# Transposes two blocks ahead of the value products, and two drains behind each ScalarE pass

## What was changed

TensorE transposes block j + 2 ahead of the product of block j, where it was block j + 1. ScalarE drains two transposed blocks behind each of the two excess passes and each of the four counting passes; before, it drained one behind each counting pass and none behind the excess passes. The first three blocks are drained ahead of the passes as before, and what is left over behind them.

```diff
                 if p < NG:
-                    excess(p, 3)
-                    excess(p, 2)
-                    for i in range(GU):
-                        count_above(p, i)
-                        for j in turns[3 + i:4 + i]:
+                    for i in range(GU + 2):
+                        if i < 2:
+                            excess(p, 3 - i)
+                        else:
+                            count_above(p, i - 2)
+                        for j in turns[3 + 2 * i:5 + 2 * i]:
                             drain_turn(p - 1, j)
                 if p >= 1:
-                    for j in turns[7 if p < NG else 3:]:
+                    for j in turns[15 if p < NG else 3:]:
                         drain_turn(p - 1, j)
                     drain_rest(p - 1)
...
             def values(k):
                 t = k // 4
-                turn(k, 0)
+
+                def step(j):
+                    if j <= t:
+                        turn(k, j)
+                    elif j == t + 1:
+                        turn_memory(k)
+
+                step(0)
+                step(1)
                 for j in range(t + 1):
-                    if j < t:
-                        turn(k, j + 1)
-                    else:
-                        turn_memory(k)
+                    step(j + 2)
                     product(k, j)
```

## What the kernel has to compute

```python
dots = jnp.einsum('bhid,bhjd->bhij', q, k) * SCALE
dots = jnp.einsum('bhij,hk->bkij', dots, pre_proj)
causal = jnp.triu(jnp.ones((n, j), bool), j - n + 1)
dots = jnp.where(causal, NEG_INF, dots)
topk_vals = jax.lax.top_k(dots, K)[0]          # K = 64
thresh = topk_vals[..., -1:]
dots = jnp.where(dots < thresh, NEG_INF, dots)
attn = jax.nn.softmax(dots, axis=-1)
out = jnp.einsum('bhij,bhjd->bhid', attn, v)
```

## Where the time went without the edit

| quantity | value |
|---|---|
| time, median of 3 runs | 2820.38 us (2819.96 to 2825.53) |
| profiled execution | 2827.31 us, span 2825.4 us |
| TensorE matmul busy | 2227.3 us, 79% |
| VectorE busy | 2221.3 us, 79% |
| ScalarE busy | 1570.8 us, 56% |
| GpSimd busy | 563.0 us, 20% |
| mean granted TensorE clock | 0.888 of full speed |

### Its profile

One profiled execution on the slowest core, in us unless ns is written; L12 is line 12 of the kernel. 1 busy time (PEld: TensorE's weight loads), 2 busy tenths in 40 slices (PEclk: granted clock), 3 DMA queues, 4 the chain that ended last, 5 costly groups with the idle time before them and its releaser, 6 DMA issues.

```text
span 2825.4 us, 34844 instructions
## 1 busy us (share of the span) xinstructions
PE 2227.3 (79%) x10182; PEld 1302.3 (46%) x10182; DVE 2221.3 (79%) x8987; ACT 1570.8 (56%) x2335; POOL 563.0 (20%) x427
## 2 busy tenths in 40 slices
PE   6599546677787668888888888898957888973997
PEld 2555333334444334455444445455434444542664
DVE  2504599999999989999999999888888878755445
ACT  1121234555666557777777777777737767661221
POOL 0000012222223222232222223223111312320000
PEclk7699667778989889999999999999978999986999
DMA  2000000000000000000000000000000000001000
GB/s 64 1 1 1 15 1 1 1 1 1 1 1 1 0 1 1 1 1 1 1 1 1 1 1 1 1 1 1 1 0 1 1 1 1 1 16 53 1 1 15
DMA packets 18021, 13.65 MB, mean 5 GB/s; under 512 B 6924, under 2 KB 15766, under 8 KB 17814
## 3 DMA queue, kind: packets, MB, share of 16 engines
q1 hardware_dynamic: 13776, 8.92, 1.2%
q10 hardware_dynamic: 4038, 2.37, 0.3%
HBM read 9.19 MB, written 2.10 MB: 4 GB/s over the span
## 4 chain that ended last, share of the span: by engine, by line
PE 45%; DVE 30%; ACT 17%; issue 6%; DVEq 2%; ACTq 1%; POOL 0%; POOLq 0%
PE bank L906 11%; PE bank L874 9%; DVE cand L1190 8%; ACT signs L591 5%; PE bank L890 5%; PE bank L986 4%; ACT R L614 3%; ACT R L564 3%; DVE W L1222 3%; DVE W L1221 3%; PE bank L891 3%; ACT R L607 2%; DVE F L1263 2%; PE bank L994 2%; PE bank L790 1%
## 5 line engine op out<-in xcount | busy, mean ns | idle before, releaser
L906 PE MATMUL bank<-WP,Y 128*128 128x512 f32 x1088 | 645.6, 679 | 168.0 <-ACT WP L621 166.2
L874 PE MATMUL bank<-hT,qT 128*128 128x512 f32 (+3 forms) x1280 | 564.9, 578 | 144.2 <-ACT R L564 96.2
L1190 DVE MAX8 cand<-R 128x8 f32<-128x12 f32 (+15 forms) x4096 | 666.9, 221 | 7.9 <-ACT R L564 7.4
L431 POOL TENSOR_TENSOR X<-R,X 128x144 f32<-128x144 f32 (+15 forms) x64 | 164.3, 2568 | 1934.0 <-ACT X L607 1934.0
L621 ACT ACTIVATE WP<-bank 128x512 f32<-128x512 f32 x544 | 320.9, 593 | 259.3 <-PE bank L891 249.0
L890 PE MATMUL bank<-ident,R 128*128 128x128 f32 x2176 | 446.2, 288 | 14.9 <-ACT R L614 14.9
L874 PEld LDWEIGHTS bank<-hT,qT 128*128 128x128 f32 x1280 | 237.7, 205 | 392.4 <-issue 185.9
L891 PE MATMUL bank<-nidentb,F 128*128 128x128 bf16 x2176 | 416.0, 226 | 0.0
L890 PEld LDWEIGHTS bank<-ident,R 128*128 128x128 f32 x2176 | 320.2, 147 | 154.6 <-issue 110.6
L564 ACT ACTIVATE R<-bank 128x1024 f32<-128x1024 f32 (+7 forms) x384 | 290.3, 773 | 156.5 <-PE bank L874 92.7
L614 ACT ACTIVATE R<-R,negm 128x144 f32<-128x144 f32 (+15 forms) x256 | 309.9, 1213 | 100.3 <-DVEq L1347 100.3
(11 more groups left out here) (239 smaller groups left out, 2720.3 us busy)
## 6 DMA issues: line engine op xcount, KB each, us to landing
out<-X SPq DMA_DIRECT2D x2, 1024.0 KB, 5.1
R<-in_L_attn_Wkv ACTq DMA_DIRECT2D x2, 512.0 KB, 8.4
R<-in_L_ffn_gate_w SPq DMA_DIRECT2D x1, 1024.0 KB, 6.4
R<-in_L_ffn_up_w SPq DMA_DIRECT2D x1, 1024.0 KB, 9.4
R<-in_L_attn_Wq ACTq DMA_DIRECT2D x1, 512.0 KB, 6.5
WP<-in_L_attn_Wo ACTq DMA_DIRECT2D x1, 512.0 KB, 11.1
R<-in_L_ffn_wi SPq DMA_DIRECT2D x1, 256.0 KB
R<-in_L_ffn_wo SPq DMA_DIRECT2D x1, 256.0 KB
```

The source lines that it names most:

```text
L431: pool.tensor_tensor(OV[i - 2][:, 0:n], S[:, k % NS, i, 0:n], OV[i - 2][:, 0:n], ALU.subtract)\
L874: last = pe.matmul(to, qT[:, k % 2, i, :], hT[:, a:b], start=True, stop=b < n, skip_group_check=True)
L906: pe.matmul(bank[6], Y[:, j, :], PT[:, (blocks_before(k) + j) % 4, :], start=(j == 0), stop=(j == k // 4))\
L1190: mark(dve.max(cand[:, :, c, i], lists(S[:, k % NS, i, 0:n], n, c)))
```

## A guess before measuring

VectorE was taken to set the pace where groups have many key blocks. Its waits of 119.8 us less 48 us of new waits gave 72 us; two thirds, 48 us, were kept: 2772 us, between 2745 and 2803.

## Measured

Change in run time: -1.8%.

The kernel takes 2772.36 us with the change (median of four runs, 2769.78 to 2775.27), against 2822.95 us before on the same chip (2819.96 to 2828.59): a ratio of 0.9817, with a 95% interval of 0.9801 to 0.9833, or 50.6 us less.

A forecast was written before the change was run, and what follows sets the result against it.

The forecast's parts named there:

- the last transposed block earlier by 4 to 5 us: In a late group of the third layer, draining among ScalarE's passes ends the last transposed block some 4 to 5 us earlier.
- both of VectorE's waits, 119.8 us: Masks' and reciprocal's waits: 45.9 and 18.3 us in the last eight groups, 31.4 and 24.2 us in some sixteen before; mostly gone.
- the price is paid in later counts: Seven drains of about 0.6 us end a late group's last count about 4.1 us later; VectorE has 2.4 us to spare.
- The price's size, 48 us: New VectorE waits: 2 us in the last 15 groups, 1 us in ten middle ones, 0.5 us in sixteen earlier ones.
- VectorE sets the pace in the late groups: In third-layer head groups with many key blocks, VectorE sets the pace, yet stands idle twice in each late group.
- Two thirds of the sum of 72 us: Of 119.8 less 48 us, two thirds kept, 48 us, as ScalarE's and TensorE's chains are nearly as long as VectorE's.
- The way to the other side, 2860 us: Drains wait for TensorE inside the passes, counts come 5 us late in 35 groups; slower by over 0.2%, chance 0.08.

## Looking back

### Why the prediction came out right, and where its steps did not

The main cause of the 50.6 us: in the wide groups TensorE now transposes the group before while ScalarE makes its six passes (two excess passes and the four that count for VectorE's threshold), instead of after them, because ScalarE drains two transposed blocks to SBUF behind each pass and so gives TensorE its banks back. In one group of 15 blocks the time from the first pass to the last drained block fell from 25.2 to 18.7 us, by 6.5 us; the distance from one threshold to the next, mean of the four groups of that width, fell from 50.38 to 43.87 us, by 6.5 us as well. With ScalarE's drains moved alone and TensorE's order left, such a group already gains 5.9 us; with TensorE's order alone, 0.9 us. Groups with 12 blocks and more gained 68.3 us in all.

The granted clock explains little of it. Before the change it fell to 0.50 of full speed, the lower of its two levels, twice in the group of 15 blocks, behind stretches of 3.47 and 1.64 us in which TensorE stood idle; with the change it stayed at 1.00 there. But the first fall lies beside ScalarE's passes, which TensorE did not hold up, and from the last drained block to the next group's first pass, where the second lies, the time fell only from 26.4 to 25.7 us.

- The forecast had the last transposed block earlier by 4 to 5 us in a late group, and both of VectorE's waits, 119.8 us (the masks' for the last transposed block, the reciprocal's for the heads), mostly gone: right, and somewhat more. The masks' wait fell from 77.3 to 0.2 us, the reciprocal's in the later 24 groups from 42.5 to 2.7 us.
- That the price is paid in later counts, for which VectorE then waits: right.
- The price's size, 48 us: this term of the sum was mis-sized, at half of what it measured. The wait for counts rose from 9.1 to 103.4 us, by 94.3 us. For the last eight groups the forecast's 2 us each was right (15.0 us in all); the 17 groups ahead of them waited 52.4 us where it had about 24 us, and the 31 groups ahead of those 36.0 us where it had 8 us. Seven more drains and 2.4 us of spare time were read from one group of 15 blocks. In a group of 9 blocks only 0.8 us was to spare, and the counts ended 3.3 us later with three more drains, which waited 1.3 us for TensorE between the passes; the forecast had no such waits. Groups with 7 to 11 blocks, which had hardly a wait to lose, became 0.6 to 1.5 us longer each, 23.7 us in all. Where two drains behind each pass were kept only for 12 blocks and more, the kernel took 2741.05 us, 31.3 us less.
- That VectorE sets the pace in the late groups: this step failed for the widest. There the loop through TensorE and ScalarE set it: passes, transposes, scores, exponentials. When the masks were written in two halves in the kernel before, the first as soon as half of the blocks were transposed, their wait fell from 77.3 to 32.2 us and the time by 3.6 us only, with 18.8 us of added work on VectorE; a group of 15 blocks kept its 50.2 us. The profile's chain of work that ended last goes through such a group of the kernel before in 138 pieces, none of them VectorE's. So the masks' wait was a sign of the long loop and hardly a cost of its own. After the change TensorE is busy for 167.1 of the 175.5 us of the four groups with 15 blocks, against 176.9 of 201.5 us before.
- Two thirds of the sum of 72 us: a guess that hit, not a worked-out step; that the time came within half a microsecond of the 2772 us is luck. With the price as measured, the forecast's own sum would have been 119.8 less 94.3, or 25.5 us, and two thirds of that 17 us. Between the first and the last threshold the time fell by 45.4 us: VectorE's idle time by 30.2 us and its busy time by 15.1 us, which the forecast did not count. Behind the last threshold, a stretch that the forecast left out, 9.3 us more were gained.
- The way to the other side, 2860 us, with counts 5 us late in 35 groups: its mechanism came, its size did not. The 2860 us ask for a wait of about 4.6 us in each of the 35 groups; the wait for counts was 1.8 us in the mean and at most 4.1 us, and the widest groups won more than it cost.

The forecast also took the two parts of the change, TensorE's transposes two blocks ahead and ScalarE's pairs of drains, for one. TensorE's order alone took 2798.92 us and the drains alone 2810.4 us, against 2824.98 us for the kernel before beside them: 26.1 and 14.6 us, 40.6 us together, where the change itself gained 50.6 us. By the times alone that difference is hardly clear of the noise, as each gain is known only to about 5 us either way; by width the traces tell more. With 12 blocks and more, the parts' gains of 15.8 and 53.1 us add up to about the 68.3 us of both. With 7 to 11 blocks the order alone gained 11.0 us and the drains alone lost 43.3 us, yet both together lost 23.7 us only: there, two blocks ahead, the second drain of a pair more often finds its block ready. Over the whole kernel the drains' waits for TensorE are 249.0 us before, 170.8 us with the drains alone, 158.2 us with the order alone and 82.1 us with both.

### What to carry to other kernels

A wait of the busiest engine need not cost what it lasts: before pricing it, follow the chain of work back through the other engines and see whether that engine is in it. Work moved into another engine's in-order queue is paid by whatever stands behind it, its own waits included; so move it where its consumer has room, here, by the one limit tried, only in groups with 12 blocks and more. When a schedule changes for loops of different widths, work the sum out for each width: one gain of 68.3 us and one loss of 23.7 us stood in the same change.

### What the runs showed of the hardware

VectorE and GpSimd held each other up, one instruction at a time. Timeline of the kernel before, a group with 15 blocks:

```profile
2239.30 2.23 DVE L1250 SCALAR_TENSOR_TENSOR R<-R,r 128x1936 f32<-128x1936 f32 x1
2241.52 4.29 POOL L431 TENSOR_TENSOR X<-R,X 128x1936 f32<-128x1936 f32 x1 [37.43 <-ACT X L607]
2241.57 2.18 DVE L1252 MAX8 r<-R 128x8 f32<-128x1936 f32 x1
2243.78 4.06 DVE L1250 SCALAR_TENSOR_TENSOR R<-R,r 128x1936 f32<-128x1936 f32 x1
2245.77 6.25 POOL L431 TENSOR_TENSOR R<-R 128x1936 f32<-128x1936 f32 x1
```

The same SCALAR_TENSOR_TENSOR takes 2.23 us alone and 4.06 us beside GpSimd's subtraction, from whose end at 2245.81 to its own end at 2247.84 are 2.03 us; GpSimd's second subtraction takes 6.25 us where the first took 4.29 us. MAX8, with one tensor read, kept 2.18 us beside GpSimd. The Trainium skill, "SBUF — State Buffer", section "SBUF: two separate sides", describes it as an exclusive lock on a port pair, held for a whole instruction, against which a VectorE operation with two SBUF inputs blocks fully while GpSimd reads SBUF. The trace agrees: about 2 us blocked on either engine.
